# The gate stage of a graph network: transposes from the accumulator, the column copy on ScalarE, four buffers for the base gates

## The diff under test

Only the last stage is changed. `base` gets four buffers in place of two, with a semaphore for each, and its loads run six tiles ahead of the stores in SyncE's program, not three. The buffer `rows` and ScalarE's copy into it are gone: TensorE transposes straight from `acc`. The copy of the transposed sums into `cols` moves from VectorE to ScalarE, which does it for tile n+3 before the gates of tile n. The programs of TensorE and ScalarE are written out for all 25 tiles, with no loop, in the order shown.

```diff
--- before.py
+++ after.py
@@ -1944,15 +1944,14 @@
 
 
         with ExitStack() as scope:
-            rows = sb("gru_rows", [TN, 2, D], F32, scope)
             cols = sb("gru_cols", [128, 2, KD, TN], F32, scope)
-            base = sb("gru_base", [TN, 2, 2 * D], F32, scope)
+            base = sb("gru_base", [TN, 4, 2 * D], F32, scope)
             total = sb("gru_total", [TN, 2, 2 * D], F32, scope)
             gate = sb("gru_gate", [TN, 2, 2 * D], F32, scope)
             outb = sb("gru_outb", [TN, 4, D], F32, scope)
-            s_input, s_turned, s_cols, s_product, s_total, s_gate, s_state, s_out, s_c = (sem("gru" + k) for k in (
-                "_in", "_tr", "_cols", "_prod", "_sum", "_gate", "_fin", "_out", "_c"))
-            s_loaded, s_stored = ([sem(f"gru_{k}{b}") for b in range(n)] for k, n in (("load", 2), ("store", 4)))
+            s_turned, s_cols, s_product, s_total, s_gate, s_state, s_out, s_c = (sem("gru" + k) for k in (
+                "_tr", "_cols", "_prod", "_sum", "_gate", "_fin", "_out", "_c"))
+            s_loaded, s_stored = ([sem(f"gru_{k}{b}") for b in range(4)] for k in ("load", "store"))
 
             with nc.Block() as block:
                 @block.sync
@@ -1961,14 +1960,15 @@
                         sp.sem_inc(s_stored[b], 16)
 
                     def load(n, b, r):
-                        sp.wait_ge(s_total, n + 1)
-                        sp.dma_start(base[:, b % 2, :], gate_tab[bass.ds(n * TN, TN), :]).then_inc(s_loaded[b % 2], 16)
+                        if not isinstance(n, int) or n >= 4:
+                            sp.wait_ge(s_total, n - 1)
+                        sp.dma_start(base[:, b, :], gate_tab[bass.ds(n * TN, TN), :]).then_inc(s_loaded[b], 16)
 
                     def store(n, b, r):
                         sp.wait_ge(s_out, n + 1)
                         sp.dma_start(out[bass.ds(n * TN, TN), :], outb[:, b, :]).then_inc(s_stored[b], 16)
 
-                    staggered(sp, NT, ((load, 3), (store, 0)), ways=4)
+                    staggered(sp, NT, ((load, 6), (store, 0)), ways=4)
                     for b in range(4):
                         sp.wait_ge(s_stored[b], 16 + 16 * ((NT + 3 - b) // 4))
 
@@ -1986,10 +1986,9 @@
                     pe.sem_inc(s_product, 2)
 
                     def turn(n, b, r):
-                        pe.wait_ge(s_input, n + 1)
                         pe.wait_ge(s_cols, n + 1)
                         for k in range(KD):
-                            last = nc.tensor.transpose(bank[b][:, k * TN:(k + 1) * TN], rows[:, b, k * 128:(k + 1) * 128], ident[0:TN, 0:TN])
+                            last = nc.tensor.transpose(bank[b][:, k * TN:(k + 1) * TN], acc[0:TN, n * D + k * 128:n * D + (k + 1) * 128], ident[0:TN, 0:TN])
                         last.then_inc(s_turned, 1)
 
                     def product(n, b, r):
@@ -1999,11 +1998,16 @@
                             last = nc.tensor.matmul(bank[2 + b][0:TN, :], cols[:, b, k, :], wf[:, 0, k, :], start=(k == 0), stop=(k == KD - 1))
                         last.then_inc(s_product, 1)
 
-                    skewed(pe, NT, turn, product)
+                    turn(0, 0, 0)
+                    for n in range(NT):
+                        if n + 1 < NT:
+                            turn(n + 1, (n + 1) % 2, (n + 1) // 2)
+                        product(n, n % 2, n // 2)
 
                 @block.scalar
                 def _(act):
                     act.sem_inc(s_gate, 2)
+                    act.sem_inc(s_cols, 2)
 
                     def gates(n, b, r):
                         act.wait_ge(s_total, n + 3)
@@ -2011,30 +2015,29 @@
                         nc.scalar.activation(gate[:, b, 0:D], total[:, b, 0:D], ACT.Sigmoid)
                         nc.scalar.activation(gate[:, b, D:2 * D], total[:, b, D:2 * D], ACT.Tanh).then_inc(s_gate, 1)
 
-                    def bring(n, b, r):
-                        act.wait_ge(s_turned, n + 1)
-                        nc.scalar.activation(rows[:, b, :], acc[0:TN, bass.ds(n * D, D)], ACT.Copy).then_inc(s_input, 1)
-
-                    staggered(act, NT, ((gates, 0), (bring, 3)))
+                    def turned(n, b, r):
+                        act.wait_ge(s_turned, n + 3)
+                        act.wait_ge(s_product, n + 1)
+                        nc.scalar.activation(cols[:, b], bank[b][:, 0:KD * TN].rearrange("p (k n) -> p k n", k=KD), ACT.Copy).then_inc(s_cols, 1)
+
+                    for m in range(-3, NT):
+                        if m + 3 < NT:
+                            turned(m + 3, (m + 3) % 2, (m + 3) // 2)
+                        if m >= 0:
+                            gates(m, m % 2, m // 2)
 
                 @block.vector
                 def _(dve):
                     dve.sem_inc(s_total, 2)
                     dve.sem_inc(s_state, 2)
-                    dve.sem_inc(s_cols, 2)
                     c = Chain(dve, s_c)
                     v = nc.vector
 
-                    def turned(n, b, r):
-                        dve.wait_ge(s_turned, n + 3)
-                        dve.wait_ge(s_product, n + 1)
-                        v.tensor_copy(cols[:, b % 2], bank[b % 2][:, 0:KD * TN].rearrange("p (k n) -> p k n", k=KD)).then_inc(s_cols, 1)
-
                     def totals(n, b, r):
                         dve.wait_ge(s_product, n + 3)
-                        dve.wait_ge(s_loaded[b % 2], r * 32 + (b // 2) * 16 + 16)
+                        dve.wait_ge(s_loaded[b], r * 16 + 16)
                         dve.wait_ge(s_gate, n + 1)
-                        v.tensor_tensor(total[:, b % 2, :], base[:, b % 2, :], bank[2 + b % 2][0:TN, :], ALU.add).then_inc(s_total, 1)
+                        v.tensor_tensor(total[:, b % 2, :], base[:, b, :], bank[2 + b % 2][0:TN, :], ALU.add).then_inc(s_total, 1)
 
                     def state(n, b, r):
                         dve.wait_ge(s_gate, n + 3)
@@ -2044,7 +2047,7 @@
                         c(v.tensor_tensor(o, o, keep, ALU.mult))
                         v.tensor_tensor(o, o, new, ALU.add).then_inc(s_state, 1)
 
-                    staggered(dve, NT, ((turned, 2), (totals, 1), (state, 0)), c, 2, ways=4)
+                    staggered(dve, NT, ((totals, 1), (state, 0)), c, 2, ways=4)
             end_stage()
```

## The program it belongs to

```python
a_in = segment_sum(feat_in[src] * iw[:, None], dst, num_segments=N)
a_out = segment_sum(feat_out[dst] * ow[:, None], src, num_segments=N)
xi = concatenate((a_in, a_out), axis=1) @ W_x2i + b_x2i
hh = h @ W_h2h
i_i, i_n = split(xi, 2, axis=1); h_i, h_n = split(hh, 2, axis=1)
input_gate = sigmoid(i_i + h_i)
new_gate = tanh(i_n + h_n)
h = new_gate + input_gate * (h - new_gate)
return x + h
```

## Where the time went without the edit

| what | us |
|---|---|
| median of three runs | 2503.54 |
| profiled execution, its time | 2504.92 |
| profiled execution, its span | 2502.6 |
| TensorE busy in the span | 1873.9 |
| VectorE busy in the span | 1603.2 |
| ScalarE busy in the span | 467.1 |
| last stage: first instruction of the chain of waits in it | 2414.50 |
| last stage: TensorE, VectorE, ScalarE busy from 2440 to 2475 us | 23.90, 25.47, 19.89 |
| last stage: share of the DMA engines from 2440 to 2475 us | 0.33 |

### One profiled run, no edit

The page is one execution under the profiler, slowest core; times in us unless marked ns, Lnnn a source line. Parts: engine busy times, 40 slices in busy tenths (PEclk is TensorE's granted clock), DMA queues, the critical chain, the costliest instruction groups (busy, mean ns, idle before and its releaser), DMA issues. The chain is left out here.

```text
span 2502.6 us, 44095 instructions
## 1 busy us (share of the span) xinstructions
PE 1873.9 (75%) x8957; PEld 1221.7 (49%) x8958; DVE 1603.2 (64%) x5135; ACT 467.1 (19%) x1860; POOL 1677.0 (67%) x1759
## 2 busy tenths in 40 slices
PE   2977753676666665561998999885299999999985
PEld 1436742443444443451333333333178877877852
DVE  6679986777777776783555555556355555555556
ACT  1400003555555554000000000002000000000014
POOL 2527776777777767776777777777676666666632
PEclk9755555878787888555556555556699999999999
DMA  8988831333333331870333333332456556556523
GB/s 286 369 298 164 159 75 47 105 106 106 105 106 105 105 96 52 232 205 19 104 105 105 104 105 104 105 105 59 134 173 201 166 190 200 167 188 200 164 84 115
DMA packets 141711, 351.51 MB, mean 140 GB/s; under 512 B 40221, under 2 KB 60885, under 8 KB 135112
## 3 DMA queue, kind: packets, MB, share of 16 engines
q0 software_dynamic: 73536, 166.29, 23.2%
q1 hardware_dynamic: 58336, 175.80, 22.7%
q10 hardware_dynamic: 9738, 8.49, 1.4%
HBM read 283.63 MB, written 66.82 MB: 140 GB/s over the span
## 5 line engine op out<-in xcount | busy, mean ns | idle before, releaser
L1059 POOL DMA_INDIRECT ag_rowb<-z_tab,ag_ixb x832 | 790.5, 950 | 269.2 <-issue 224.5
L1163 DVE TENSOR_TENSOR acc<-acc,bank 125x261 f32 (+2 forms) x1248 | 526.5, 422 | 479.8 <-PE bank L1211 436.3
L1211 PE MATMUL bank<-ag_rowb,ag_selb 128*125 128x257 f32 (+1 forms) x1664 | 712.5, 527 | 96.6 <-DVE ag_selb L1143 43.7
L1211 PEld LDWEIGHTS bank<-ag_rowb,ag_selb 128*125 128x125 f32 x1664 | 353.1, 243 | 437.6 <-DVE ag_selb L1143 274.0
L1059 POOL DMA_INDIRECT ag_rowb<-h_tab,ag_ixb x416 | 400.5, 963 | 194.6 <-issue 109.2
L1486 POOL DMA_INDIRECT back<-stage_bw,stage_bp x392 | 403.4, 1029 | 133.7 <-issue 122.6
L1919 PE MATMUL bank<-hb,block_in 125*125 125x257 f32 (+1 forms) x1450 | 374.5, 381 | 36.4 <-DMA block_in<-back 36.4
L1215 PE MATMUL bank<-ag_scl,ag_selb 128*125 128x261 f32 x832 | 290.9, 502 | 56.8 <-ACT ag_scl L1079 23.9
L1919 PEld LDWEIGHTS bank<-hb,block_in 125*125 125x125 f32 (+1 forms) x1450 | 272.0, 188 | 81.7 <-DMA block_in<-back 37.2
L1215 PEld LDWEIGHTS bank<-ag_scl,ag_selb 128*125 128x125 f32 x832 | 191.6, 247 | 137.3 <-DVE ag_selb L1146 64.8
L910 PE MATMUL bank<-s_part,es_sel_o 125*128 125x100 bf16 (+1 forms) x2496 | 155.8, 234 | 116.8 <-DVE es_e L892 50.3
(11 more groups left out here) (302 smaller groups left out, 1629.7 us busy)
## 6 DMA issues: line engine op xcount, KB each, us to landing
back<-zero SPq DMA_DIRECT2D x25, 1812.5 KB, 47.1
block_in<-back SPq DMA_DIRECT2D x25, 1812.5 KB, 8.5
es_rows_l<-row_local SPq DMA_DIRECT2D x104, 256.0 KB
es_rows_o<-row_other SPq DMA_DIRECT2D x104, 256.0 KB
ag_rowb<-z_tab,ag_ixb POOLq DMA_INDIRECT x832, 2.8
ag_rowb<-h_tab,ag_ixb POOLq DMA_INDIRECT x416, 2.8
back<-stage_bw,stage_bp POOLq DMA_INDIRECT x392
gate_tab<-base_res SPq DMA_DIRECT2D x25, 250.0 KB
```

The costliest lines, as they stand in the source:

```text
L1059: nc.gpsimd.indirect_dma_start(rows[:, k % RB, 0:D], None, table, bass.IndirectOffsetOnAxis(ap=ix[:, k:k + 1], axis=0)).then_inc(s_rows[k ...
L1163: nc.vector.tensor_tensor(o, o, bank[k % BANKS][0:TN, 0:W], ALU.add).then_inc(s_added, 1)
L1211: nc.tensor.matmul(o[:, 0:W], sel[:, k % RING, :], rows[:, k, 0:W], start=True, stop=True).then_inc(s_product, 1)
```

## A guess before measuring

The base-gate ring bounded the last stage at 3.08 us a tile, the engines afterwards at 2.25: 23 tiles save 0.83 us each, 19 us, less 1.5 at the start, leaving 17.5, so 2486 us, between 2479 and 2495.

## Measured

About level: a run takes 0.16% less time than it did.

The changed kernel takes 2499.0 us (median of eleven runs, 2496.47 to 2505.11) against 2503.54 us (median of eleven runs beside it, 2500.85 to 2508.26): a ratio of 0.9984, 95% interval 0.9977 to 0.9992. It is faster by 4.5 us, where 17.5 were forecast. The profiled execution has a span of 2495.2 us. Of the 7.4 us between the spans, 2.5 lie ahead of the last stage, whose first load is issued at 2412.03 us in place of 2414.57; nothing was changed there, and in the six profiled executions of this case that load is issued anywhere from 2409.74 to 2415.87 us. From the first load to the end the stage takes 83.2 us in place of 88.0, so 4.9 us less.

The account below looks back on a forecast made before the run.

Parts of the forecast that it names:

- the ring: Last stage, base-gate loads and sums: 5.27 us load plus 0.70 us sum, 3.08 us a tile; four buffers give about 1.6.
- The path to the other side: Last stage, stores behind waiting loads: transfers of 10.5 us give 3.25 us a tile, ending at 2509 us; slower, chance 0.03.
- The pace of the engines: Last stage, TensorE, VectorE and ScalarE handing work round: 2.25 us a tile, a little above the 2.0 of VectorE.
- Nine of ten table loads: ScalarE's loop in the last stage: loses the 1.28 us table load of each turn, nine of ten.
- The start: Beginning of the last stage: gives back about 1.5 us, with one table load of 1.28 us staying there.
- The first gates: ScalarE at the start of the last stage: they now stand behind the turning of tile 3, part of about 1.5 us lost.

## Looking back

### Why the prediction was wrong

**What was measured, and its cause.** The kernel gained 4.5 us (2503.54 to 2499.0), not 17.5, because the last stage is bound by the rate of its transfers, not by the number of buffers. All of them have 125 rows, and they keep 0.33 of the 16 DMA engines busy, as a mean 5.3 engines, at 125 GB/s. They end one after the other, a load 2.01 us after the store before it and a store 1.07 us after the load; the kernel passed a tile in 3.08 us before and in 3.05 after. With each load and store of the changed kernel cut in 112 and 13 rows, and nothing else touched but the counts that its semaphores wait for, the rate rose to 170 GB/s, the pace fell to 2.12 us and the kernel took 2479.6 us. With eight output buffers in place of four and the transfers left whole, the rate stayed at 125 GB/s and the pace at 3.07 us. The Trainium skill, page "DMA: Bandwidth & Descriptors", section "Why a DMA increments its semaphore by 16 and not by 1", says that a transfer uses the largest number of engines, up to 16, that divides the slowest dimension of both its source and its destination. By that rule 125 rows get five engines, 112 get 16 and 13 get 13; the trace agrees, with five small packets for each transfer of 125 rows and 29 for a pair of 112 and 13 (174 for six pairs).

**The step that failed.** With two buffers for the base gates, a load and the sum that frees its buffer make a ring, and the prediction took the 5.27 us of the load for a latency that four buffers would overlap: "Four buffers let four tiles pass per such ring: about (5.3 + 0.9) / 4 = 1.6 us a tile, no longer the limit." Of the ring it said that "Nothing else needs that long." But for 2.01 of those 5.27 us the load's packets hold the DMA engines that all these transfers share, and a store holds them for another 1.07 in each tile. These times add up from tile to tile, to 3.08 us, however many buffers there are. The first load of the stage, with no load or store of the stage ahead of it, took 3.9 us from its issue to its last packet before the change and 4.0 after, so some 1.3 of the 5.27 us are, as an estimate, its wait behind others. With more in flight each transfer only waited longer: in the changed kernel a store took 9.33 us until its buffer was free, and four output buffers gave 12.19 us for four tiles. What told it was in the profile before, and the prediction left it out: a DMA share of 0.33 and 125 GB/s from 2440 to 2470 us with never a gap, 116 to 132 GB/s in slices of 0.75 us. Where the engines set the pace there are gaps: in the kernel before with each transfer cut in 112 and 13 rows, the same slices go from 3 to 276 GB/s. Read as a mean of 16 engines, 0.33 looks like idle room.

**The path to the other side.** The prediction named stores behind loads, 10.5 us each, as the way to 3.25 us a tile and 2509 us. The wait came at 9.33 us, near that size, but as a sign of the rate and not as a cause: with eight output buffers the wait for stores went, the sums waited for loads instead, the pace was 3.07 us and the kernel took 2497.05 us.

**Where the gain came from.** With two buffers the first sum had to free one before a third load could start, and that sum waits for a product made at the lower of the clock's two levels (1.2 GHz; granted 0.50 from 2414 to 2420 us): it took 3.79 us, and the next product in the chain of waits, with 1.00 granted from 2423 us on, 1.78. The stage moved 71 GB/s in its first 12 us. With four loads issued at once it moved 111 in its first 14, and the stage was 4.9 us shorter. The kernel before with four base buffers alone, and none of the work on TensorE, ScalarE and VectorE, took 2499.12 us, the same as the whole change.

**What held.** The pace of the engines, put at 2.25 us a tile, was sound: 2.12 us once transfers did not bind, with VectorE busy 28.53 of 30 us. Nine of ten table loads went. The start was put 1.5 us longer and was not: from the first load to the third sum it took 11.04 us before (2414.57 to 2425.61) and 10.58 after (2412.03 to 2422.61). The first gates did come later, as forecast, 8.46 us after the first load in place of 7.55, but the first sum came earlier, after 4.62 us in place of 5.48. The change has a worth that the transfers hid: with each transfer cut in two the kernel before took 2491.4 us and the changed one 2479.6, 11.8 us less. In the chain of waits of the former a table load and the row copy stand in each turn, and the changed kernel has neither there; how much of the 11.8 us is theirs, and how much the two added buffers', was not tried apart.

### What to carry to other kernels

Before adding buffers to a ring of transfers, find out whether the transfers already follow one another without a pause. The bytes of one turn over the mean rate of the same stretch always give its pace, so that is no test. Look at the rate in fine slices (here 116 to 132 GB/s at 0.75 us) and at how far apart transfers end that were issued together (here 2.01 to 2.08 us for loads). Where the turn of the ring is the sum of such times, here 2.01 and 1.07 us, more buffers only lengthen each wait. A flat share well under 1 asks for a look at the shape of the transfers; here 125 rows cut in 112 and 13 were worth 12.9 us in the kernel before (2504.27 to 2491.4) and 19.4 in the changed one (2499.0 to 2479.6). When a wait changes its name and the pace stays, look for what both waits share.

### What the runs showed of the hardware that was not expected

The instruction that issues a transfer can itself take longer. In the kernel before SyncE took 0.27 us for a load. With eight output buffers, where SyncE ran far ahead of the engines, its timeline shows:

```profile
2442.39 0.97 SPq L1969 DMA_DIRECT2D out<-gru_outb  x1
2443.40 2.17 SPq L1965 DMA_DIRECT2D gru_base<-gate_tab  x1
2445.62 1.29 SPq L1969 DMA_DIRECT2D out<-gru_outb  x1
2446.95 1.57 SPq L1965 DMA_DIRECT2D gru_base<-gate_tab  x1
```

The four add to 6.00 us for two tiles, about the 6.1 that two tiles take, and in the chain of waits from 2400 us on the issues of loads and stores are the two largest parts, 22.4% and 14.2%. SyncE went at the pace of the transfers here, and no wait on a semaphore shows it. That a full queue holds the instruction back is a guess that was not tried.

A load alone takes about twice as long as it adds to a stream of loads: at the start of the changed kernel the first landed 4.0 us after its issue, and the next four 2.01 to 2.08 us after one another.

VectorE's first operation of the new state took 452 ns on average in the changed kernel and 586 with the split, against 418 before. Its instances of 0.69 us lie over a residual of GpSimd, as at 2423.21 us in the changed kernel, where GpSimd works from 2422.90 to 2423.62. That the two slow each other was not tried.
